# Half chunks of weights behind every second unit's transpose instead of every unit's

## The edit

The halves of (WV, 3) and (WVI, 3) were issued ahead of the transposes of units 5, 6, 7 and 8; they are now issued ahead of units 5, 7, 9 and 11. Those of (WO, 0) and (WO, 1) move from units 12 to 15 to units 12, 14, 16 and 18; those of (WO, 2) and (WO, 3) from units 28 to 31 to units 28, 30, 32 and 34; those of the next batch's (WQ, 0) from units 44 and 45 to units 44 and 46. The waits ahead of the first half of each group stay at units 5, 12, 28 and 44. "Behind unit 10" and "ahead of unit 11" mean the same place in the order.

```diff
                 for u0, w0, c0, w1, c1 in ((5, WV, 3, WVI, 3), (12, WO, 0, WO, 1), (28, WO, 2, WO, 3)):
-                    if u0 <= u < u0 + 2:
-                        load_half(w0, c0, u - u0)
-                    if u0 + 2 <= u < u0 + 4:
-                        load_half(w1, c1, u - u0 - 2)
+                    if u in (u0, u0 + 2):
+                        load_half(w0, c0, (u - u0) // 2)
+                    if u in (u0 + 4, u0 + 6):
+                        load_half(w1, c1, (u - u0 - 4) // 2)
                 if b < NB - 1:
                     if u == 44:
                         sp.wait_ge(s_op, 16 * b + 4)
-                    if 44 <= u < 46:
-                        load_half(WQ, 0, u - 44)
+                    if u in (44, 46):
+                        load_half(WQ, 0, (u - 44) // 2)
```

## The program it belongs to

```python
q     = rms_norm(x @ q_w + q_b, nq_s).reshape(B, S, H, D)
k_txt = rms_norm(txt_ctx @ k_w + k_b, nkt_s).reshape(B, -1, H, D)
v_txt = (txt_ctx @ v_w + v_b).reshape(B, -1, H, D)
out_txt = sdpa(q, k_txt, v_txt)
k_img = rms_norm(img_ctx @ ki_w + ki_b, nki_s).reshape(B, -1, H, D)
v_img = (img_ctx @ vi_w + vi_b).reshape(B, -1, H, D)
out_img = sdpa(q, k_img, v_img)
return (out_txt + out_img).reshape(B, S, INNER) @ o_w + o_b
```

## The kernel as it stood

| what | value |
|---|---|
| time, median of 3 runs (lowest to highest) | 1254.08 us (1253.95 to 1255.16) |
| profiled execution: its time, its span | 1253.64 us, 1251.8 us |
| busy over the span: TensorE, VectorE, ScalarE, GpSimd | 94%, 86%, 70%, 37% |
| stretch 450 to 640 us (batch 1): TensorE, VectorE busy | 185.31 and 176.60 of 190.00 us |
| stretch 184 to 400 us (batch 0): TensorE, VectorE busy | 211.62 and 198.43 of 216.00 us |
| stretch 680 to 890 us (batch 2): TensorE, VectorE busy | 205.05 and 188.81 of 210.00 us |
| stretch 920 to 1130 us (batch 3): TensorE, VectorE busy | 205.14 and 187.37 of 210.00 us |
| share of the DMA engines in these four stretches | 0.92, 0.87, 0.87, 0.86 |
| transfers `ws<-w_split` of half a chunk | 60, median 5.4 us from issue to landing |
| landing of the half chunk issued behind unit 11, batches 0 to 3 | 4.0, 4.1, 4.4, 5.7 us |
| transposes `pt<-ring` | 256, median 3.3 us from issue to landing, 1.23 us to issue one |

### Its profile

How to read it: one execution, slowest core, us unless ns; L and a number is a source line. 1 busy time by engine, 2 the same in 40 slices (tenths; PEclk the granted TensorE clock), 3 DMA queues, 4 the chain that set the end, 5 groups by cost and what they waited for, 6 DMA issues and landing times.

```text
span 1251.8 us, 21408 instructions
## 1 busy us (share of the span) xinstructions
PE 1181.6 (94%) x6332; PEld 614.3 (49%) x6343; DVE 1080.2 (86%) x3049; ACT 876.4 (70%) x2000; POOL 463.8 (37%) x963
## 2 busy tenths in 40 slices
PE   4988689999999999999999999999999999999997
PEld 2467434434446844444458544444486444444443
DVE  6899679999978689999868799999596999977885
ACT  6988538877467768775487588773865887746774
POOL 1324104555224235554133255550241455542330
PEclk9988899999999999999999999999999999999999
DMA  9858758999796969997958599979865899787543
GB/s 349 325 202 333 286 223 204 202 202 184 170 280 172 283 169 232 190 198 158 286 178 268 180 198 196 216 150 220 275 196 207 219 180 204 158 247 175 106 113 96
DMA packets 404828, 263.82 MB, mean 211 GB/s; under 512 B 348229, under 2 KB 365253, under 8 KB 393450
## 3 DMA queue, kind: packets, MB, share of 16 engines
q1 hardware_dynamic: 404416, 262.36, 80.5%
q10 hardware_dynamic: 298, 0.11, 0.0%
HBM read 138.91 MB, written 36.86 MB: 140 GB/s over the span
## 4 chain that ended last, share of the span: by engine, by line
PE 56%; DVE 16%; issue 12%; ACT 9%; DMA 3%; POOL 3%; ACTq 0%; DVEq 0%; SPq 0%
PE psum L1871 16%; PE psum L1873 15%; PE psum L1872 15%; PE psum L2133 5%; DVE ring L1709 5%; ACT ring L1134 4%; POOL snmax L898 3%; PE psum L2143 3%; DVE ring L1693 2%; DMA pt<-ring 1%; DVE ws L1340 1%; DMA vt<-in_L_xattn_o_w_dram 1%; ACT ws L967 1%; DVE xres L1664 1%; DVE smax L1693 1%
## 5 line engine op out<-in xcount | busy, mean ns | idle before, releaser
L1134 ACT ACTIVATE ring<-ring,snmax 128x257 f32<-128x257 f32 (+1 forms) x512 | 254.7, 500 | 123.4 <-POOL snmax L898 123.3
L1871 PE MATMUL psum<-xc,ws 128*128 128x255 f16 (+2 forms) x768 | 239.6, 312 | 10.7 <-DVE ws L1340 8.2
L1872 PE MATMUL psum<-xc,ws 128*128 128x255 f16 (+2 forms) x768 | 239.4, 312 | 0.0
L1873 PE MATMUL psum<-xc,ws 128*128 128x255 f16 (+2 forms) x768 | 239.3, 312 | 0.0
L1693 DVE CUSTOM_DVE_ANT_0 ring<-psum,rob,rq 128x257 f32<-128x257 f32 (+1 forms) x512 | 225.0, 477 | 0.0
L1709 DVE SCALAR_TENSOR_TENSOR ring<-ring,srp 128x257 f16<-128x257 f32 (+1 forms) x512 | 222.9, 479 | 0.3 <-ACT ring L1143 0.3
L898 POOL TENSOR_SCALAR snmax<-smax 128x2 f32<-128x2 f32 x256 | 85.3, 333 | 265.9 <-DVE smax L1693 265.8
L908 POOL TENSOR_SCALAR ring<-ring,srec 128x255 f16<-128x255 f32 x256 | 141.0, 551 | 27.6 <-DMA pt<-ring 3.7
L1143 ACT ACTIVATE ring<-ring,srp 128x257 f16<-128x257 f32 x256 | 127.8, 499 | 1.4 <-POOL srp L904 1.4
L860 POOL CAST kt<-ring 128x512 f16<-128x512 f32 x64 | 66.1, 1043 | 110.3 <-ACT ring L1019 110.3
L1871 PE MATMUL psum<-pt,vt 128*128 128x512 f16 x256 | 97.3, 380 | 9.3 <-DMA pt<-ring 8.4
(11 more groups left out here) (268 smaller groups left out, 2418.3 us busy)
## 6 DMA issues: line engine op xcount, KB each, us to landing
ws<-w_split SPq DMA_DIRECT2D x50, 1024.0 KB, 6.9
ws<-w_split SPq DMA_DIRECT2D x60, 512.0 KB, 5.4
w_split<-ws SPq DMA_DIRECT2D x16, 1024.0 KB, 5.1
w_split<-pt SPq DMA_DIRECT2D x8, 1024.0 KB, 6.6
vt<-in_L_ffn_w_dram SPq DMA_DIRECT2D x8, 704.0 KB, 8.3
ffn_t<-vt SPq DMA_DIRECT2D x3, 1408.0 KB, 12.1
qt<-in_L_xattn_q_w_dram SPq DMA_DIRECT2D x8, 512.0 KB, 9.6
vt<-in_ctx_dram SPq DMA_DIRECT2D x4, 1024.0 KB, 5.3
```

Of the source, the lines that this page charges most:

```text
L1134: e = act.activation(exps(n)[:, c0:c1], exps(n)[:, c0:c1], ACT.Exp, bias=snmax[:, n % 8, k:k + 1], accum_out=ssum[:, n % 8, k:k + 1])
L1871: pe.matmul(dst, lh, rh, start=first, stop=False)
L1872: pe.matmul(dst, lh, rl, start=False, stop=False)
L1873: return pe.matmul(dst, ll, rh, start=False, stop=last)
```

## Measured

The edit hardly moved the run time (+0.33%).

The changed kernel takes 1257.51 us (median of 12 runs, 1255.08 to 1262.13), the kernel before 1253.95 us (median of 12 runs, 1252.23 to 1255.53). The ratio, which is that of the means, is 1.0033, with a 95% interval of 1.0024 to 1.0042: slower by 3.6 us in the medians, 4.1 us in the means. Its times also spread more widely, over 7 us against 3.3 us. The traced execution took 1256.5 us, with a span of 1254.7 us.

The account below looks back on a forecast made before the run. The prediction took TensorE to bound the unit loops, its waits adding directly to the end. Its sum was 1254.1 - 7 (transpose waits) + 1 (VectorE) + 3.6 (late half) = 1251.7 us, range 1247.5 to 1256.0.

Parts of the forecast that it names:

- TensorE is the bound, its remaining waits add directly to the end.: In the unit loops TensorE is busy nearly without gaps, so its remaining waits add directly to the end.
- About 7 of the 8.4 us of waits for transposes will go.: TensorE's waits for transposed probabilities, mostly at units 12 to 15 and 28 to 31: about 7 of 8.4 us saved.
- 1 us given back to VectorE: In these stretches VectorE, 89 to 93% busy, returns about 1 us as new waits for its row maxima.
- The late half costs 0.9 us in each batch.: Last half of (WVI, 3) lands after slot 18 wants it: 0.9 us in each of four batches, 3.6 us.
- The landing time: Last half of (WVI, 3): 4.0 to 5.7 us to land, as behind unit 11, hence at 485.3 to 487.0.
- the sum: Batch 1, units 8 to 11: from 476.87, three issues of 1.28 us and one half of 0.63 give 481.3 us.
- The strongest way to slower: Late half costs about 1.9 us four times, transposes save only half their waits: 1257.5 us.

## Afterwards

### Why the prediction was wrong

The prediction was 1251.7 us, a small gain, with a range of 1247.5 to 1256.0 us. Measured were 1257.5 us, a loss of 3.6 us.

**Main cause.** The last half chunk of (WVI, 3) now lands about 2 us after TensorE wants it in slot 18, in every batch: waits of 2.19, 1.87, 1.93 and 1.83 us. With the halves of that one chunk pair put back in their old places, and everything else still spread, the kernel took 1253.82 us against 1253.23 us for the kernel before, which is no difference; with only that pair spread it took 1260.69 us. How the wait turns into time has two parts. It eats TensorE's lead over VectorE, that is the time for which finished scores lie there before VectorE reads them (2.15 us at unit 19 of batch 1 before, 0.13 us after). And in the traced execution the longest of the four waits was followed by a fall of the granted clock to 0.50 for 3.4 us, in which VectorE ran dry and lost 2.1 us: that batch is 2.1 us longer than with the pair put back, the other three are 0.1 to 0.4 us longer. With the wait filled by 1.94 us of extra products, so that TensorE is just as late but never idle, the time was 1254.62 us against 1253.67. Of the 3.6 us, then, about 2.6 go with the idleness and about 1 with the lateness, each known to about a microsecond. That the idleness costs its part through the clock in the executions without a trace, too, is inferred from the one with a trace.

**"TensorE is the bound, its remaining waits add directly to the end."** This was the step that failed first. It was read from TensorE's busy share over whole cores, 97%, against 89 to 93% for VectorE. Cut at slot 18 the picture turns: in batch 1 of the kernel before, TensorE is busy for 41.30 and VectorE for 38.34 of 41.59 us up to there, and TensorE for 89.41 and VectorE for 91.92 of 92.76 us from there to slot 63. VectorE sets the length of that part, and TensorE runs ahead of it by a lead that grows from 2.4 us at slot 18 to over 4 us. An extra 3.02 us of TensorE work at slot 38 of every batch left the time at 1253.57 us against 1253.67. The Trainium skill, Perfetto Trace Analysis, section Optimization Strategy, says that kernels sometimes have several regimes and that the most-contended engine changes over time; this trace agrees, with the two pairs of numbers above.

**"About 7 of the 8.4 us of waits for transposes will go."** They went, all of them. That they would be worth 7 us less 1 us given back to VectorE was wrong: with these waits gone and no late half, the kernel took 1253.82 us against 1253.23, so they were worth nothing. This one term makes up nearly all of the 5.8 us by which the forecast missed. The waits in slots 24 and 40 fell where the lead was 3.4 and 4.6 us, and all but one were shorter than 1.5 us. With them gone, TensorE's waits for VectorE's maxima rose from 3.7 to 8.4 us, and slots 18 to 63 of batch 1 took 92.75 us in place of 92.76.

**"The late half costs 0.9 us in each batch."** The place was right, the size of the wait was not: 1.83 to 2.19 us. The landing time was taken from the half behind unit 11 in the kernel before, 4.0 to 5.7 us, which goes out with no other half ahead of it. In the changed kernel another half and two transposes are ahead. In batch 1 of the kernel before, the halves of chunk 3 of the values and of the first output chunks that go out behind another half took 4.7 to 6.1 us, and from the moment where the sum put its issue the late half took 5.7 us (its issue was held back by 1.2 us and the landing took 4.47 us more). That is the upper end of the range that the prediction gave, and a value near its middle was used. That four times 0.9 us, 3.6 us in all, comes so near to the loss that was measured is luck: the waits were twice as long, the lead hid most of them, and the fall of the clock, which the prediction did not have, put the larger part back.

**The fall of the clock** was in none of the terms. A wait of about 2 us was priced at 2 us.

**The strongest way to slower** that the prediction named gave 1257.5 us, and its wait of 1.9 us four times was met. The agreement of the total is chance: it let half of the waits for transposes stay, which all went, and priced the rest on TensorE.

What stays open is how the 7 us spread of the single times comes about. Four waits per execution, each of which may or may not be followed by a fall of the clock at about 2 us each, would give such a spread, but only one execution of the changed kernel was traced, with one fall. The mean granted clock on record for each execution does not decide it. One fall of 3.4 us to half takes 0.0014 off this mean; the slowest execution, 1262.13 us, has 0.984, lower than all others, but the four of 1259.4 to 1259.9 us have 0.988, as have many of the kernel before. Another way to lose time is not excluded for these executions: ScalarE and GpSimd, too, wait for transposes that land late (2.0 and 14.2 us in the traced execution, none and 3.7 us before). With that chunk pair alone spread, such waits reached VectorE, with gaps of 0.9 to 1.3 us in three batches whose clock did not fall and which were 1.4 to 2.0 us longer.

### What to carry to other kernels

Before a wait is counted as time, find which engine is without gaps in that very part of the loop, and measure the lead of the engine that waits: extra work shorter than the lead was free here, and the same 3 us in each of four batches cost 4 us in all at one slot and nothing twenty slots later. When a transfer is issued later, take its landing time from transfers that have the same traffic queued ahead of them, and look at the first consumer behind the smallest lead. Where TensorE has to be late, being idle there can cost more than being late. And when transfers that free buffers land later, follow every engine that writes these buffers, not TensorE alone.

### What the runs showed of the hardware

The fall of the granted clock after short waits in a busy stretch was not expected. It came three times inside the cores of the eight traces, each for 3.4 us and within about 1 us of the end of a TensorE wait: one of 2.19 us in the changed kernel, one of 2.02 us in the kernel before, for transposes, in batch 3, and one of 2.11 us with chunk 3 of the values alone spread. Other waits, up to 2.14 us, had no fall behind them, and no fall came without such a wait ahead of it. The row of the kernel before:

```profile
1018.60 0.38 PE L1871 MATMUL psum<-pt,vt 128*128 128x512 f16 x1 [2.02 <-DMA pt<-ring]
```

While the clock is at half, products start every 0.43 us in place of 0.22 us. The Trainium skill, TensorE: Matmul & The Clock Gate, Part 1, says that the default state is throttled and that activity releases the throttle; the runs agree in kind, since all three falls came behind idle waits of over 2 us and the kernel whose waits in slot 18 were filled with products had no fall inside a core. One trace of that kernel is little proof, though: four others of the eight had none either.

Moving a transfer forward by 2.5 us in the order of issues brought its landing forward by 1.4 us only. With half chunks and transposes in one queue, SyncE was held at an issue until an earlier half had all but landed (485.84 us for the issue, 486.03 for that landing, in batch 1 of the changed kernel; 0.06 to 0.19 us between the two in all four batches), so a late issue there was a sign of the backlog and not its cause.
